# Decoder layer on one core: TensorE multiplies a tile of ones ahead of the first weights, and two key products instead of one stand ahead of the first transposes

## The chip, the core and the metric

One core of a Trainium2 chip runs the whole kernel as one launch. The core has five engines that run their own streams of instructions and wait for each other through semaphores: TensorE (products and transposes, into PSUM), VectorE, ScalarE, GpSimd, and SyncE, which here only starts transfers. The metric is the device time of one execution in microseconds, lower is better. A profile is one execution recorded instruction by instruction; its span runs from the first to the last recorded instruction.

## The reference

Everything is float32. `x` is 2 x 1024 tokens of 256 features. The layer is three blocks, each with a norm in front and a sum behind:

```python
x = x + attn(layernorm(x))                      # decayed linear attention, 16 heads of 16
x = x + xattn(layernorm(x), ctx, fside, mask)   # cross-attention, 16 heads of 64, 154 context rows
x = x + ffn(layernorm(x))                       # 8 experts, two per token, plus a shared one

def attn(x):                                    # cut
    q, k, v = split(x @ w_qkv, 3)
    q, k = elu(q) + 1, elu(k) + 1
    # for two decays a, b of each head: running sums over the tokens
    #   run[t] = decay * run[t-1] + (k * v)[t], and the same of k
    # out = q * run_kv / sum_over_head(q * run_k)
    return concat(out_a, out_b) @ w_out

def xattn(x, ctx, fside, mask):                 # cut
    q, k, v = x @ Wq + bq, ctx @ Wk + bk, ctx @ Wv + bv
    att = softmax(where(mask, -inf, q @ k.T / 8 * fside))
    return (att @ v) @ Wo + bo
```

The keys of the cross-attention, `ctx @ Wk + bk`, don't depend on `x` at all: they can be computed as soon as the context and the weights have landed.

## The kernel before

The 2048 tokens are treated as 16 tiles of 128, four tiles (512 tokens) to a chunk, so there are four chunks. The program is written engine by engine: in the block of each engine its instructions stand in the order in which they run, and there is no planner; the order of each list is the schedule. A semaphore is waited for where data passes from one engine to another. The eight banks of PSUM are handed out in turn (`bank.take`), and TensorE waits for a bank's last eviction before it fills it again.

The start of the kernel is what the change touches. The transfers are issued on two queues: SyncE's takes the first 512 tokens in two parts, the first half of `Wk` (keys 0 to 3), `w_qkv`, the next 512 tokens and so on; ScalarE's takes the identity, the constants, the context and small tensors. VectorE takes the statistics of the first chunk (L976, L978), GpSimd turns them into scale and shift (L1480 to L1485), and ScalarE (L766) and VectorE (L988) write the normalised chunk. TensorE transposes it with the identity as the moving operand (`turned`, L366, eight transposes to a chunk, two banks of four), ScalarE (L756) and, for the first chunk, VectorE (L1262) copy it out of PSUM, and TensorE projects it (`project`, L411, two products of 512 columns each, which a profile shows as four instructions since a float32 product is two). ScalarE takes the exponential and the positive part (L795, L796), VectorE makes phi = elu + 1 of them (L1008) and runs the decayed sums as scans (L1030).

Ahead of these first transposes TensorE has one piece of other work: `keys(0, 1)`, the key product of heads 0 and 1 (two products of 308 columns, L381), which ScalarE evicts with its bias (L775) between its norm and its copy of the transposes. The other six that follow the second chunk's transposes are `keys(1, 7)`; the eighth comes later. In ScalarE's list the same calls stand at the same places, since evictions must come in the order of the products.

The tile `ones` (128 x 128) is written by GpSimd as its first instruction of the kernel proper (L1534), with a semaphore behind it (`zeroed`, event "ones"); before the change TensorE reads it only much later, in `place` (L594), where it adds up counts over tokens.

Of the kernel before, what the change touches and what calls it, by code (L numbers as in the profile page):

```python
# [15 lines left out]
P = 128  # L16
# [144 lines left out]
def decoder(nc, A, xs, out):  # L161
    with ExitStack() as ctx:
        def sb(name, shape, dt=F32):
            return ctx.enter_context(nc.sbuf_tensor(name, shape, dt))
# [4 lines left out]
        def signal(name, events):  # L169
            return Signal(sem(name), events)  # L170

        pb = ctx.enter_context(nc.psum_tensor("pb", [P, 8, 512], F32))
# [6 lines left out]
        ones = sb("ones", [P, P])  # L179
# [126 lines left out]
        zeroed = signal("zeroed", ["ones", "cnt", "pad0", "pad1"])  # L306
# [46 lines left out]
        def _(e):  # L353
            w = Waits(e)

            def turned(k, c):
                for h in range(2):
                    u = bank.take(("xnT", k, c, h))
                    w.wait_ge(in_id, 32)
                    w.wait_ge(normed.sem, normed[k, c])  # L360
                    if (k, c) in SPLIT:
                        w.wait_ge(helped.sem, helped[k, c])
                    w.wait_ge(free[u.e], u.empty)
                    b2 = NORMS.index((k, c)) % 2
                    for i in range(4):
                        ins = e.transpose(pb[:, u.i, i * P:(i + 1) * P], xn[:, b2, i, h * P:(h + 1) * P], ident[:, :])  # L366
                    ins.then_inc(full[u.i], 1)
# [6 lines left out]
            def keys(lo, hi):  # L374
                for j in range(lo, hi):
                    u = bank.take(("key", j))
                    w.wait_ge(in_ctx, 16)
                    w.wait_ge(in_wk[j // 4], 16)
                    w.wait_ge(free[u.e], u.empty)
                    for k in range(2):  # L380
                        ins = e.matmul(pb[:, u.i, 0:PW], wk[:, k, j * P:(j + 1) * P], ctxT[:, k, :, 0:SK],  # L381
                                       start=(k == 0), stop=(k == 1))
                    ins.then_inc(full[u.i], 1)
# [236 lines left out]
                    if i == 0 and amid is not None:  # L620
                        amid()

            keys(0, 1)
            turned(1, 0)
            project(0, "k", 0, 2)
            scan_rest(0)
            turned(1, 1)
            keys(1, 7)
            for c in range(3):
                densum(c)  # L630
                project(c + 1, "k", 0, 2)
# [112 lines left out]
        def _(e):  # L744
            w = Waits(e)

            def turned(k, c):
                r = SLOT[k, c]
                n = NORMS.index((k, c))
                if n >= 3:  # L750
                    d = spent(NORMS[n - 3])
                    w.wait_ge(full[d.i], d.filled)
                for h in range(1 if n == 0 else 2):
                    u = bank["xnT", k, c, h]
                    w.wait_ge(full[u.i], u.filled)
                    e.copy(xnT[:, r, h, :], pb[:, u.i, :]).then_inc(free[u.i], 1)  # L756

            def normalise(k, c):
                n = NORMS.index((k, c))
                if n >= 2:  # L760
                    d = bank[("xnT", *NORMS[n - 2], 1)]
                    w.wait_ge(full[d.i], d.filled)
                    w.wait_ge(to_xs, 128 * sum(kc[0] == 3 for kc in NORMS[:n - 1]))
                w.wait_ge(rooted.sem, rooted[(k, c), 3])
                for i in range(2 if (k, c) in SPLIT else 4):
                    ins = e.activation(xn[:, n % 2, i, 0:D], x[:, 4 * c + i, :], ACT.Identity,  # L766
                                       bias=nm[:, n % 2, i:i + 1], scale=rs[:, n % 2, i:i + 1])
                ins.then_inc(*normed.next((k, c)))

            def keys(lo, hi):  # L770
                w.wait_ge(in_bqk, 16)
                for j in range(lo, hi):
                    u = bank["key", j]
                    w.wait_ge(full[u.i], u.filled)
                    e.activation(kT[:, :, j, :], pb[:, u.i, 0:PW].rearrange("p (b k) -> p b k", b=B), ACT.Identity,  # L775
                                 bias=bqk[:, 1, j:j + 1]).then_inc(free[u.i], 1)
# [87 lines left out]
            e.dma_start(selT, A["selT"]).then_inc(in_cst, 16)  # L864

            normalise(1, 0)
            keys(0, 1)
            turned(1, 0)
            w.wait_ge(in_cst, 48)
            e.activation(dec2[:, :, :], dec[:, :, :], ACT.Exp, scale=-1.0).then_inc(*decexp.next(0))  # L870
# [1 line left out]
            normalise(1, 1)  # L872
            scan(0, PHI[1:4])
            turned(1, 1)
            keys(1, 7)
            for c in range(3):
                scan(c + 1, PHI[0:1])
                if c == 0:
# [924 lines left out]
```

## Time and profile before

| | |
|---|---|
| time, median of 3 runs | 597.67 us (595.5 to 597.82) |
| the profiled execution, and its span | 597.44 us, 595.6 us |
| TensorE products, share of the span | 570.6 us, 96% |
| TensorE loads of weights | 435.1 us, 73% |
| VectorE | 441.6 us, 74% |
| ScalarE | 311.1 us, 52% |
| GpSimd | 231.7 us, 39% |

A row of the order of time has the start in us, the time busy, the engine (PE is TensorE's products, PEld its loads of weights, DVE VectorE, ACT ScalarE, POOL GpSimd, SPq the queue of SyncE), the line of the kernel, the operation, what it writes and reads, its shape and the count of instructions merged into the row; in brackets stands how long the engine was idle before it and what ended the idle time. TensorE's instructions overlap one another: the length of a single one holds its whole way through the array, so the pace is read from the starts, or from the length of a row of many.

### The profile page before, as it was taken

How to read it: one execution, taken by the hardware profiler on the slowest of the kernel's cores; microseconds unless marked ns; L12 is line 12 of the kernel's file. 1: busy time of each engine (PE TensorE's matmuls, PEld its weight loads, DVE VectorE, ACT ScalarE, POOL GpSimd, SP SyncE). 2: the span in 40 equal slices, each digit the busy share in tenths (PEclk: the TensorE clock that was granted, in tenths of full speed). 3: DMA queues.
4: the chain of work that ended last, by engine and by line, in shares of the span. 5: the costliest groups of instructions: out<-in, count | busy, mean ns of one | idle time of the engine just before them, and what ended most of it. 6: DMA issues, size and time to landing. Idle time of an engine off the chain costs nothing.

```text
span 595.6 us, 11035 instructions
## 1 busy us (share of the span) xinstructions
PE 570.6 (96%) x3625; PEld 435.1 (73%) x3625; DVE 441.6 (74%) x818; ACT 311.1 (52%) x984; POOL 231.7 (39%) x227
## 2 busy tenths in 40 slices
PE   4999999999999999999999999999999999999993
PEld 2556566788797978788787877878777777777772
DVE  3899999999795979949697599666575555555552
ACT  2533424368869795895968857615323232323220
POOL 1110110207581844386342862434264433343333
PEclk9999999999999999999999999999999999999998
DMA  8910004162650412315123247783544443433423
GB/s 304 350 70 1 1 1 162 52 213 96 252 188 25 150 66 85 137 63 190 61 86 129 71 136 206 267 314 89 162 107 80 63 64 57 68 63 65 65 34 35
DMA packets 36583, 68.91 MB, mean 116 GB/s; under 512 B 5152, under 2 KB 29440, under 8 KB 34048
## 3 DMA queue, kind: packets, MB, share of 16 engines
q1 hardware_dynamic: 28240, 58.13, 29.5%
q0 software_dynamic: 7152, 9.34, 9.4%
q10 hardware_dynamic: 1136, 0.73, 0.4%
q8 instruction: 30, 0.49, 0.4%
q14 instruction: 25, 0.20, 0.1%
HBM read 56.76 MB, written 15.38 MB: 121 GB/s over the span
## 4 chain that ended last, share of the span: by engine, by line
PE 49%; DVE 21%; issue 12%; DMA 9%; POOL 4%; ACT 2%; POOLq 1%; SPq 0%; DVEq 0%
DMA out_dram<-R 8%; PE pb L701 7%; DVE R L1030 6%; PE pb L470 6%; PE pb L570 6%; PE pb L605 6%; PE pb L520 5%; PE pb L536 4%; PE pb L487 4%; PE pb L721 3%; DVE R L1053 3%; PE pb L617 2%; DVE R L1008 2%; PE pb L540 1%; DVE R L1072 1%
## 5 line engine op out<-in xcount | busy, mean ns | idle before, releaser
L821 ACT ACTIVATE R<-R,mx 128x154 f32<-128x154 f32 x256 | 104.3, 414 | 0.0
L701 PE MATMUL pb<-R 128*128 x312 | 98.7, 459 | 0.0
L1591 POOL DMA_INDIRECT out_dram<-R x39 | 60.6, 1553 | 96.4 <-DMA out_dram<-R 63.1
L938 ACT ACTIVATE R<-R 128x352 f32<-128x352 f32 x39 | 19.4, 497 | 116.4 <-DVE R L1432 116.4
L701 PEld LDWEIGHTS pb<-R 128*128 128x128 f32 x312 | 56.2, 190 | 24.8
L470 PE MATMUL pb<-xnT,wq 128*128 128x256 f32 x256 | 58.0, 383 | 0.0
L721 PE MATMUL pb<-R 128*128 (+1 forms) x234 | 57.0, 380 | 0.0
L812 ACT ACTIVATE R<-pb,bq 128x256 f32<-128x256 f32 x64 | 30.1, 474 | 48.2 <-PE pb L470 48.2
L470 PEld LDWEIGHTS pb<-xnT,wq 128*128 128x128 f32 x256 | 47.8, 190 | 7.9 <-issue 1.2
L1505 POOL DMA_INDIRECT xs_dram<-xn,pos x32 | 32.2, 1005 | 50.5 <-DVE pos L1214 42.0
L833 ACT COPY R<-pb 128x512 f32<-128x512 f32 x80 | 40.8, 614 | 17.3 <-PE pb L520 17.2
L821 ACT ACTIVATION_READ_ACCUMULATOR R<-R,mx 128x1 f32 x256 | 49.2, 192 | 0.0
L1480 POOL TENSOR_TENSOR sd<-mv,cst 128x4 f32<-128x4 f32 x12 | 9.8, 815 | 99.9 <-DVE mv L978 99.8
L1109 DVE SCALAR_TENSOR_TENSOR R<-R 128x2464 f32<-128x2464 uint8 (+1 forms) x17 | 48.6, 2861 | 0.0
L1098 DVE TENSOR_TENSOR R<-pb,R 128x924 f32<-128x924 f32 (+1 forms) x48 | 45.2, 997 | 2.7 <-PE pb L487 2.0
L411 PE MATMUL pb<-xnT,R 128*128 128x512 f32 x96 | 45.0, 622 | 0.8 <-issue 0.8
L721 PEld LDWEIGHTS pb<-R 128*128 128x128 f32 (+1 forms) x234 | 41.6, 191 | 4.3 <-issue 0.2
L1116 DVE TENSOR_REDUCE mx<-R 128x16 f32<-128x2464 f32 (+1 forms) x17 | 43.6, 2565 | 0.4
L605 PE MATMUL pb<-xnT,sw 128*128 128x256 f32 (+1 forms) x192 | 43.5, 381 | 0.0
L570 PE MATMUL pb<-wo,R 128*128 128x256 f32 x192 | 42.5, 380 | 0.0
L570 PEld LDWEIGHTS pb<-wo,R 128*128 128x128 f32 x192 | 36.4, 190 | 5.4 <-issue 0.4
L605 PEld LDWEIGHTS pb<-xnT,sw 128*128 128x128 f32 (+1 forms) x192 | 34.2, 181 | 7.0 <-issue 0.8
(169 smaller groups left out, 1117.2 us busy)
## 6 DMA issues: line engine op xcount, KB each, us to landing
R<-in_fside_dram SPq DMA_DIRECT2D x16, 1232.0 KB, 5.6
R<-in_L_ffn_w_dram SPq DMA_DIRECT2D x16, 352.0 KB, 4.9
R<-xs_dram SPq DMA_DIRECT2D x39, 129.0 KB, 2.1
R<-in_mask_dram SPq DMA_DIRECT2D x16, 308.0 KB, 2.9
KV<-in_ebias_dram SPq DMA_DIRECT2D x2, 1440.0 KB, 10.4
out_dram<-x SPq DMA_DIRECT2D x4, 512.0 KB, 3.7
R<-in_L_ffn_w_dram SPq DMA_DIRECT2D x8, 256.0 KB, 4.3
out_dram<-in_x_dram SPq DMA_DIRECT2D x1, 1920.0 KB, 10.7
```

Of the source, the lines that this page charges most:

```text
L411: ins = e.matmul(pb[:, u.i, :], wqkv[:, k, col * P:(col + 1) * P], xnT[:, r, k, :], start=(k == 0), stop=(k == 1))
L470: ins = e.matmul(pb[:, u.i, 0:256], wq[:, k, j * P:(j + 1) * P], xnT[:, r, k, cols], start=(k == 0), stop=(k == 1))
L570: ins = e.matmul(pb[:, u.i, 0:D], oT[:, j, q * P:(q + 1) * P], wo[:, j, :], start=(j == 0), stop=(j == 7))
L605: ins = e.matmul(pb[0:mw, u.i, q * 256:q * 256 + 256], wm[:, k, lo:lo + mw], xnT[:, r, k, cols], start=(k == 0), stop=(k == 1))
L701: ins = e.matmul(pb[:, u.i, 0:F], xsT[:, s % 2, k, :], ew13[:, bass.ds(w_reg[s] * 1408 + q * 704 + k * F, F)], start=(k == 0), stop=(k == 1))
L721: ins = e.matmul(pb[:, u.i, 0:D], sT[0:mw, s % 2, m, :], ew2[0:mw, bass.ds(w_reg[s] * 768 + m * D, D)], start=(m == 0), stop=(m == 2))
L821: ins = e.activation(att[t % 3][:, h, :], att[t % 3][:, h, :], ACT.Exp, bias=mx[:, a4, 1, h:h + 1], accum_out=mx[:, a4, 2, h:h + 1])
L833: e.copy(pT[:, hf, 2 * k:2 * k + 2, :], pb[:, u.i, :].rearrange("p (i q) -> p i q", i=2)).then_inc(free[u.i], 1)
L1098: e.tensor_tensor(att[t % 3][:, 2 * lo:2 * hi, :].rearrange("p (r h) k -> p r h k", r=2), pb[:, u.i:u.i + 2, 0:n * SK].rearrange("p r (h k ...
L1109: e.scalar_tensor_tensor(out=att[t % 3][:, lo:hi, :], in0=mk[:, s, lo:hi, :], scalar=-BIG, in1=att[t % 3][:, lo:hi, :], op0=ALU.mult, op1= ...
L1116: e.tensor_reduce(mx[:, a4, 0, lo:hi], att[t % 3][:, lo:hi, :], AX.X, ALU.max).then_inc(*topped.next((t, hs, 0)))
L1591: e.indirect_dma_start(out=out, out_offset=bass.IndirectOffsetOnAxis(ap=xsl[:, s % NR, D:D + 1].bitcast(U32), axis=0), in_=sY[:, s % 4, :] ...
```

## The change

TensorE waits for the tile of ones and multiplies it by itself sixteen times, into a corner of bank 7 which nothing reads and which the next user of the bank overwrites. Then two key products instead of one come ahead of the first transposes, and five instead of six behind the second. ScalarE's evictions follow the same order.

```diff
@@ TensorE @@
-            keys(0, 1)
+            def idle_products():
+                w.wait_ge(zeroed.sem, zeroed["ones"])
+                for _ in range(16):
+                    e.matmul(pb[:, 7, 0:P], ones[:, :], ones[:, :], start=True, stop=True)
+
+            idle_products()
+            keys(0, 2)
             turned(1, 0)
             project(0, "k", 0, 2)
             scan_rest(0)
             turned(1, 1)
-            keys(1, 7)
+            keys(2, 7)
@@ ScalarE @@
             normalise(1, 0)
-            keys(0, 1)
+            keys(0, 2)
             turned(1, 0)
...
             turned(1, 1)
-            keys(1, 7)
+            keys(2, 7)
```

## Rows read from the trace of the kernel before

**Rows 1.** The page's first line: the span.
```profile
span 595.6 us, 11035 instructions
```

**Rows 2.** TensorE's waits, whole run: waiter, releaser, total us, times, longest.
```profile
PE pb L381 <- DMA R<-in_L_xattn_Wk_dram: 7.2, 1, 7.2
```

**Rows 3.** Chain of waits, first 60 us: start, us, what.
```profile
1.26 3.59 DMA x<-in_x_dram
...
10.11 1.94 PE pb L366 x8
12.04 0.83 issue
12.87 3.77 PE pb L411 x4
...
17.78 0.70 DVE R L1008
```

**Rows 4.** Stretches: bounds, length, busy time by engine, granted clock, DMA share, GB/s.
```profile
13.00:14.00 1.00, 1.00 (x2) 0.48 (x3) 0.93 (x5) 0.00 (x0) 0.00 (x0) 1.00 1.11 349
17.00:60.00 43.00, 42.44 (x240) 25.46 (x238) 41.49 (x56) 19.32 (x38) 2.07 (x4) 1.00 0.38 127
```

**Rows 5.** Order of time: TensorE's slow and fast pieces, and ScalarE behind projections.
```profile
7.23 2.39 PE L381 MATMUL pb<-R 128*128 128x308 f32 x4 [7.23 <-DMA R<-in_L_xattn_Wk_dram]
...
16.66 0.60 ACT L795 ACTIVATE R<-pb 128x512 f32<-128x512 f32 x1 [4.75 <-PE pb L411]
...
25.19 1.04 PE L366 MATMUL pb<-ident,xn 128*128 128x128 f32 x8
...
26.06 6.39 PE L381 MATMUL pb<-R 128*128 128x308 f32 x24
...
34.22 1.98 PE L411 MATMUL pb<-xnT,R 128*128 128x512 f32 x4
...
36.24 0.60 ACT L795 ACTIVATE R<-pb 128x512 f32<-128x512 f32 x1 [3.24 <-PE pb L411]
```

**Rows 6.** Order of time, TensorE's loads of weights in the first projections.
```profile
16.42 0.34 PEld L411 LDWEIGHTS pb<-xnT,R 128*128 128x128 f32 x1 [0.52 <-issue]
...
17.03 0.19 PEld L411 LDWEIGHTS pb<-xnT,R 128*128 128x128 f32 x1 [0.28 <-issue]
```

**Rows 7.** Order of time, the other engines' work around the first projection.
```profile
0.73 0.20 POOL L1534 MEMSET ones<- 128x128 f32 x1 [0.29 <-POOLq L1793]
...
9.91 0.50 ACT L775 ACTIVATE KV<-pb,bqk 128x308 f32<-128x308 f32 x1
...
12.08 0.69 DVE L1262 COPY xnT<-pb 128x512 f32<-128x512 f32 x1 [2.43 <-PE pb L366]
...
12.69 0.42 DVE L976 BATCH_NORM_STATS2 st<-x 128x6 f32<-128x256 f32 x1
...
15.28 0.16 DVE L1002 TENSOR_SCALAR bq<-bqk 128x8 f32<-128x8 f32 x1
```

**Rows 8.** Ones as weights; stretches of transposes with products behind (timeline, line, chain).
```profile
L594 PE MATMUL pb<-gt,ones x8: 276/276/276, 246.8 to 415.3; 128*128 128x32 f32 x8
...
322.03 0.39 PE L594 MATMUL pb<-gt,ones 128*128 128x32 f32 x2
...
401.56 1.06 PE L366 MATMUL pb<-ident,xn 128*128 128x128 f32 x8 [1.12 <-DVE xn L988]
402.46 1.46 PE L617 MATMUL pb<-sw,wq 128*128 128x256 f32 x6
...
175.45 3.49 PE pb L520 x32
178.94 1.88 PE pb L536 x16
```

**Rows 9.** Transfer of the second 512 tokens: its issue; KB and us to landing.
```profile
2.78 0.49 SPq L1624 DMA_DIRECT2D x<-in_x_dram x1
...
x<-in_x_dram SPq DMA_DIRECT2D x1, 512.0 KB, 8.8
```

## The prediction, made before the changed kernel ran

> **What bounds the kernel now.** I read the page first, then TensorE's waits, the chain of waits over the first 60 us, the stretches, and the instructions in order of time with the loads of weights beside them. The page gives the profiled span, 595.6 us [rows 1]; that execution took 597.44 us, so 1.84 us lie around the span. TensorE has one long wait in the whole run: 7.2 us at its very start, for the first key weights [rows 2]. The chain shows what sets the time there, and it is another thing than these weights: the first tokens land at 4.85 and go through the norm, the transposes start at 10.11 and take 1.94, then 0.83 for the copy out of PSUM, then 3.77 for the first projection, and at 17.78 VectorE starts its first phi [rows 3]. From there VectorE is the limit: it works 41.49 of the 43 us from 17 to 60 [rows 4]. So an earlier phi moves everything behind it, and nothing else in the first 17 us counts.
>
> Two of the links are slow because of TensorE's pace. Eight transposes take 1.94 us at 10.11 and 1.04 at 25.19; the four instructions of a projection bring ScalarE its input 3.79 us after their start at 12.87 (16.66), and 2.02 after it at 34.22 (36.24) [rows 5]. That is 1.2 GHz against 2.4. The load of weights at 16.42 takes 0.34, the one at 17.03 takes 0.19 [rows 6]: the clock rose between them, and TensorE had worked without a break from 12.87. Before that it had worked from 7.23 to 9.62 and 10.11 to 12.05, with breaks of 0.49 and 0.82, and stayed slow. The granted clock reads 1.00 in the slow stretch too [rows 4], so in this trace I go by the pace, not by that column.
>
> **The change, part by part.** (1) Sixteen products of the tile of ones, from when GpSimd has written it: 0.73 plus 0.20 [rows 7], so from about 1.0 us. No row shows when TensorE could have started; a later start shifts the end below by as much. A float32 product is two records: one call with ones as the stationary side gives L594 x2, together 0.39 us, of which the last takes 0.276, so 0.114 from one to the next at full clock [rows 8]. At half clock I take twice that, 0.228; the slow transposes give 1.94 / 8 = 0.243 with their tail inside [rows 3], so the value is no guess. There are 32 records: all slow they take 7.3 us and end at 8.3; all fast 3.65 us and end at 4.65. They run without a break, as the work behind 12.87 did, so I expect the clock to rise on the way and take the middle: 16 records slow (to 4.65), 16 fast, the end at 6.5. The weights land at 7.2, so these products cost nothing and leave a break of about 0.7 us.
>
> (2) The key products: eight instructions instead of four stand ahead of the transposes. At full clock 24 take 6.39, that is 0.266 each [rows 5], so 2.13 for eight: from 7.23 to 9.36, before the transposes can start at 10.11 (they wait for the norm). At half clock four take 2.39 [rows 5], eight 4.8, and the transposes would start at 12.0, 1.9 later. With the clock up it is free; cover is 0.75 us. The ones may end as late as 10.11 - 2.13 = 7.98 before anything is late.
>
> (3) The transposes: 1.04 instead of 1.94, a gain of 0.90, end at 11.15. ScalarE has a second key eviction in front of its half of the copy: its first begins at 9.91 and takes 0.50 [rows 7], so two last to 10.91 and its copy is done near 11.5. VectorE's copy of the other half starts 0.03 behind the transposes and takes 0.69 [rows 7]: it ends at 11.87, later, so the second eviction is hidden by 0.37. The projection starts 0.10 after, at 11.97 (12.87 before).
>
> (4) The projection: 2.02 instead of 3.79 until ScalarE starts, a gain of 1.77; ScalarE at 13.99. ScalarE takes 17.78 - 16.66 = 1.12 until phi [rows 3, 5], so phi starts at 15.11 instead of 17.78. Sum: 0.90 + 1.77 = 2.67.
>
> (5) What is late next: VectorE itself, with the statistics of the second 512 tokens and the decays, from 12.69 to 15.44 [rows 7]. They follow the copy, so they move by 0.90 to 14.54, and phi finds VectorE free with 0.57 to spare. These tokens land at 2.78 + 8.8 = 11.58 [rows 9], and are wanted at 11.79; each 0.1 that they come later than 12.36 costs 0.1.
>
> (6) One key product less behind the second transposes: four records, 1.06 us of TensorE near 26 to 32. VectorE is the limit there, so I count nothing. At most these 1.06 us could count, if TensorE were late for the sums of the first denominators.
>
> The transfers of later stages start when SyncE sees a product or an eviction done, so they move along; those that start by themselves are all issued in the first 27 us, for work that comes later. Nothing is moved past a DMA issue on any queue, and no wait is added but that for the ones; behind it on TensorE stand only the key products, which wait longer anyway.
>
> Sum by the profiled execution: 597.44 - 2.67 = 594.77. It lies 0.23 under the median of the runs shown (597.67), so I forecast 595.0.
>
> A rule of the Trainium skill speaks against step 4: "TensorE: Matmul & The Clock Gate", Part 4 (PE-mode transpose), says that transposes do not count as work for the clock. By it the stretch between the key products and the projection would count as idle, and the sum would stand or fall with whether the clock lasts through it. What rows show is this. In the changed kernel that stretch goes from 9.36 to 11.97, 2.6 us with nothing but eight transposes. At 401.56 TensorE had idled 1.12 and then did eight transposes, and the products behind them came six in 1.46, full pace; at 175.45 it did nothing but transposes for 3.49, and the 16 products behind took 1.88, as everywhere [rows 8]. So the clock outlasts such a stretch, and the trace doesn't bear the rule out as a loss.
>
> **Rivals.** *The clock falls back.* The break before the weights, the 0.75 us behind the key products and the 0.82 of the copy add up, and the projection runs slow again. For it: breaks of 0.49 and 0.82 kept the clock down at the start. Against it: the stretches of rows 8, in which it was up already and stayed. Then only the 0.90 of the transposes is gained: 596.8. By the rule of the skill above this would be the likely course.
>
> *The ones hold TensorE (slower).* If each ones record waited for its own load of weights instead of overlapping it, a record costs 0.19 + 0.114 = 0.30 at full clock and 0.34 + 0.228 = 0.57 at half [rows 6, 8]. With the clock up at 4.65 as above, six are done by then and 26 take 7.8: the end is 12.4, the key products end at 14.5, and the transposes are 4.4 late. With 2.67 back from the clock the kernel is 1.7 slower: 599.4. It decides from a mean of (7.98 - 1.0) / 32 = 0.218 a record. For it: all 32 use the same tile, and there are only 1.5 us between my 6.5 and 7.98 (were all slow, the end at 8.3 would cost 0.3). Against it: L594 has ones as its weights too and went at 0.114 with the load inside.
>
> *Nothing is left of it.* In some runs the clock may rise early already, and the median gains little: 597.4. For it: one of the three runs took 595.5, 2.2 less than the others, about the size of the gain. Against it: the two others and the profiled execution, 597.82, 597.67 and 597.44, are the slow start that I read here.
>
> **How the numbers follow.** Forecast 0.70, the fall-back 0.12, the ones in the way 0.08, nothing left 0.10. The likeliest case's own range is 594.3 (part 6 counts in part) to 595.6 (tokens late, or the clock up a little after 7.2). The lower end goes to 593.3, since a run can lie 2.2 lower, as one of the three did, and a median may catch part of that; the upper takes in the fall-back and nothing left: 597.4. That leaves out the slower case and little else. About 0.5%, 3.0 us, is what a measurement of this kernel can tell from no change: faster is under 594.7, slower above 600.7 by that bound. My gain of 2.67 lies just inside it. Of the forecast's 0.70 half falls under 594.7 by the scatter of the runs: faster 0.35. The slower case at 599.4 is itself inside the bound unless its pace is worse; I give slower 0.06. Same 0.59.
>
> **What would show it.** TensorE busy from about 1.0; 32 records whose pace halves between 4 and 8; eight key records at 0.27 from 7.2; transposes still starting at 10.11 but done in about 1.05; ScalarE's first exponential near 14.0, VectorE's first phi near 15.1, and every later landmark 2.7 earlier. The forecast is wrong if key records at 0.51 reach past 10.1, if the transposes start later than 10.2, if the loads of weights of the first projection take 0.34, or if the 2.7 at phi has shrunk by 60 us.

## The result, and the profile after

Over 15 runs of each kernel the median went from 597.67 us (595.2 to 597.86) to 595.04 (594.8 to 596.78). The ratio of the times is 0.9971, 95% interval 0.9962 to 0.9981: faster, clear of the measurement, by 0.29% on the mean and 0.44% on the medians, within the half per cent named in the prediction. Mean and median differ because the runs of either kernel lie at two levels; what makes them is looked for below.

The profiled execution took 594.97 us with a span of 593.2, 2.4 less than before. The page, its first line and that of the engines:

```profile
span 593.2 us, 11099 instructions
PE 572.0 (96%) x3657; PEld 438.7 (74%) x3657; DVE 441.3 (74%) x818; ACT 310.8 (52%) x984; POOL 231.6 (39%) x227
```

There are 64 instructions more: 32 products and 32 loads of weights of the ones. The order of time over the first 16 us (TensorE, ScalarE, VectorE), which answers [rows 5, 7]:

```profile
0.99 5.32 PE L626 MATMUL pb<-ones 128*128 128x128 f32 x32 [0.99 <-POOL cnt L1541]
...
7.90 2.31 PE L381 MATMUL pb<-R 128*128 128x308 f32 x8 [1.59 <-DMA R<-in_L_xattn_Wk_dram]
...
10.21 0.90 ACT L781 ACTIVATE KV<-pb,bqk 128x308 f32<-128x308 f32 x2
...
10.40 1.06 PE L366 MATMUL pb<-ident,xn 128*128 128x128 f32 x8 [0.19 <-ACT xn L772]
...
14.85 0.16 DVE L1008 TENSOR_SCALAR bq<-bqk 128x8 f32<-128x8 f32 x1
```

The ones end at 6.31, the weights land near 7.9 in this execution, the eight key records take 2.31 and are out of the way 0.19 before the transposes, and these take 1.06 instead of 1.94. The chain of waits, which answers [rows 3]:

```profile
1.26 3.89 DMA x<-in_x_dram
...
12.30 1.97 PE pb L411 x4
14.29 0.60 ACT R L801
...
15.41 0.70 DVE R L1014
```

The ones' records by themselves, shortest, median and longest in ns (the long ones are those at half pace):

```profile
L626 PEld LDWEIGHTS pb<-ones x32: 192/193/334, 1.0 to 5.9; 128*128 128x128 f32 x32
```

In the chain the first projection takes 1.97 instead of 3.77, and phi starts at 15.41 instead of 17.78: 2.37 earlier, the whole of the 2.4 by which the span is shorter. The waits of TensorE over the whole run, which answer [rows 2], have another one at their head; the line under them is the same wait in the profile of before:

```profile
PE pb L429 <- DVE R L1059: 1.7, 2, 1.3
PE pb L381 <- DMA R<-in_L_xattn_Wk_dram: 1.6, 1, 1.6
```

```profile
PE pb L429 <- DVE R L1053: 0.6, 2, 0.4
```

TensorE now waits 1.3 us ahead of the first sums of the denominators (L429), and 0.4 within them; before, it waited 0.6 in all, none of its two waits over 0.4. The longer wait costs nothing by itself, since VectorE is the limit there, but it turns up again.

### The profile page after: what moved, and what is told of

It reads as the page before. It is cut to its first block, busy times and chain, and to the rows that moved or that the text cites. A ratio compares the mean times of both kernels' runs of the same rounds, so it can differ in the third digit from the quotient of the medians.

```text
span 593.2 us, 11099 instructions
## 1 busy us (share of the span) xinstructions
PE 572.0 (96%) x3657; PEld 438.7 (74%) x3657; DVE 441.3 (74%) x818; ACT 310.8 (52%) x984; POOL 231.6 (39%) x227
## 4 chain that ended last, share of the span: by engine, by line
PE 51%; DVE 21%; issue 13%; DMA 7%; POOL 3%; ACT 2%; POOLq 1%; SPq 0%; DVEq 0%
PE pb L707 7%; DMA out_dram<-R 6%; DVE R L1036 6%; PE pb L470 6%; PE pb L570 6%; PE pb L605 6%; PE pb L520 5%; PE pb L536 4%; PE pb L487 4%; PE pb L727 4%; PE pb L617 3%; DVE R L1059 3%; PE pb L582 2%; DVE R L1014 2%; PE pb L540 1%
## 5 line engine op out<-in xcount | busy, mean ns | idle before, releaser
L411 PE MATMUL pb<-xnT,R 128*128 128x512 f32 x96 | 43.0, 600 | 0.8 <-ACT xnT L762 0.8
L1430 DVE TENSOR_TENSOR R<-pb,KV 128x352 f32<-128x352 f32 x39 | 20.5, 525 | 25.9 <-PE pb L707 23.7
```

Of the source, the lines that this page charges most:

```text
L411: ins = e.matmul(pb[:, u.i, :], wqkv[:, k, col * P:(col + 1) * P], xnT[:, r, k, :], start=(k == 0), stop=(k == 1))
```

## The experiments

The theory after the comparison: what counts is TensorE's pace at the first transposes and the first projection, and nothing else of the change. Its rivals: that the second key product matters by itself; that some later thing makes the runs of both kernels lie at two levels. (Of the 15 runs of the changed kernel eleven lie at 594.8 to 595.3, with a mean granted clock of 0.994 to 0.996 over the whole run, and four at 596.3 to 596.8 with 0.992.)

**The ones alone.**

```diff
-            keys(0, 2)      # both engines
+            keys(0, 1)
...
-            keys(2, 7)
+            keys(1, 7)
```

> The ones alone, with one key product ahead of the transposes as before. If the clock is all that matters: the transposes take about 1.05 us and the first projection brings ScalarE its input 2.0 us after its start, phi starts near 15.1 to 15.4, and the common time is 594.9, as with the whole change; the break between the key product and the transposes grows from 0.2 to about 1.3 us, which may let the clock fall in more runs (596.5). If the second key product is what keeps the clock up until the transposes: most runs at 596.5 or above, and loads of weights of 0.34 us in the first projection.

Median 594.78 of 12 runs (594.64 to 596.47), ratio to before 0.9971 (0.9959 to 0.9982). Order of time of TensorE, and then phi in the chain of waits:

```profile
0.99 6.47 PE L626 MATMUL pb<-ones 128*128 128x128 f32 x32 [0.99 <-POOL cnt L1541]
...
10.20 1.07 PE L366 MATMUL pb<-ident,xn 128*128 128x128 f32 x8 [1.60 <-ACT xn L772]
...
30.02 0.65 PE L429 MATMUL pb<-R 128*32 128x128 f32 x16 [0.30 <-DVE R L1059]
```

```profile
15.20 0.70 DVE R L1014
```

TensorE idles 1.60 between the key product and the transposes and is still at full pace behind it. The ones bring the whole gain; the second key product adds none. The same 32 records of ones took 5.32 in the profile of the change and take 6.47 here: the clock rises at one time or another within them. Two of the 12 runs lie near 596.4 with a clock of 0.992, as in the change.

**The second key product alone.**

```diff
-            idle_products()
             keys(0, 2)
```

> The second key product alone, no ones. If the clock is what matters: eight key records at 0.51 to 0.6 us from 7.2 to 7.9 end at 11.4 to 12.1, the transposes start there instead of at 10.1 to 10.4, and phi comes at 18.0 (projection fast) to 19.8 (slow) instead of 17.8: 597.9 to 599.7, slower than before by 0.3 to 2.0. If the second key product gains by itself (less work behind the second transposes, longer unbroken work): 595 to 596.5.

Median 596.70 of 12 (595.42 to 598.29), ratio 1.0002 (0.9989 to 1.0015). The profiled execution was the slowest of them, 598.29; order of time, and then the projection and phi in the chain of waits:

```profile
8.58 4.45 PE L381 MATMUL pb<-R 128*128 128x308 f32 x8 [8.58 <-DMA R<-in_L_xattn_Wk_dram]
12.81 1.88 PE L366 MATMUL pb<-ident,xn 128*128 128x128 f32 x8
```

```profile
15.52 1.97 PE pb L411 x4
...
18.63 0.70 DVE R L1013
```

The eight key records run at half pace and push the transposes from 10.1 to 12.8. That is step 2's price with the cover gone, here 2.7 instead of 1.9: the weights also landed 1.3 later than in the profile of before, while the eight records took somewhat less than the 4.8 reckoned there. But TensorE worked without a break from 8.58, the clock was up by the end of the transposes, and the projection is fast. Over the runs it is no change, and not the loss that was expected (597.9 to 599.7): in the profiled one loss and gain do not cancel, and how the faster ones went no trace shows.

**Eight products of ones instead of sixteen.**

```diff
-                for _ in range(16):
+                for _ in range(8):
```

> Eight products of ones instead of sixteen, the rest as in the change: 16 records, about 3.5 us at half clock, done near 4.5, and a break of 2.7 to 3.4 us until the weights. If unbroken work right up to the weights is needed: key records at 0.51 again, transposes near 12, 597.9 to 599.7 as without the ones. If any early work is enough: 594.9 as with sixteen.

Median 596.95 of 12 (595.4 to 599.38), ratio 1.0006 (0.999 to 1.0022). Order of time of TensorE, and then one stretch (granted clock third from the end):

```profile
8.24 3.88 PE L381 MATMUL pb<-R 128*128 128x308 f32 x8 [3.47 <-DMA R<-in_L_xattn_Wk_dram]
11.92 1.20 PE L366 MATMUL pb<-ident,xn 128*128 128x128 f32 x8
```

```profile
8.00:12.00 4.00, 3.75 (x9) 2.48 (x10) 0.73 (x2) 1.61 (x3) 0.74 (x2) 0.60 1.06 380
```

TensorE idled 3.47 behind the short row of ones. The key products began fast, then the clock fell (0.60 is the mean of a stretch that begins fast and goes on slow) and came back at the transposes. So the median lies between the two that were expected, 594.9 and 597.9 or more. Early work that ends this long before the weights gains nothing over the runs.

**Thirty-two products.**

```diff
-                for _ in range(16):
+                for _ in range(32):
```

> Thirty-two products of ones instead of sixteen: 64 records. With a rise near 4.3 they end at 9.7, the key products at 11.8, the transposes start 1.4 late: 596.3. With a late rise (7.8) they end near 11.5, the transposes start 3.2 late: 598. So a median of 596.3 to 597.5 if TensorE being held is what costs; 594.9 if the ones' number does not matter, or if they overlap with the keys.

Median 597.09 of 12 (596.29 to 597.89), ratio 1.0007 (0.9995 to 1.002). Order of time of TensorE:

```profile
0.99 9.62 PE L626 MATMUL pb<-ones 128*128 128x128 f32 x64 [0.99 <-POOL cnt L1541]
10.45 2.24 PE L381 MATMUL pb<-R 128*128 128x308 f32 x8
12.52 1.04 PE L366 MATMUL pb<-ident,xn 128*128 128x128 f32 x8
```

Too many ones hold TensorE: the transposes start 2.1 later than in the change, and the whole gain is gone. So sixteen lie between a row too short and a row too long.

**Ones up to the weights, and ahead of the projection.** 22 instead of 16 products first, and three more behind the transposes:

```diff
-            idle_products()
+            idle_products(22)
             keys(0, 2)
             turned(1, 0)
+            idle_products(3)
             project(0, "k", 0, 2)
```

> 22 products of ones ahead of the keys, which end near 7.6 when the clock rises at 4.3, and three more between the transposes and the projection (0.65 us in a break of 0.83). If the runs of the changed kernel at 596.5 with a mean clock of 0.992 are those in which the clock fell back in one of these breaks: every run at 594.8 to 595.1, mean clock 0.995. If they have another cause: some 4 of 15 remain at 596.5. If the ones get in the way in runs in which the clock rises late: some runs at 595.5 to 597 with the transposes late.

Median 595.5 of 12 (594.64 to 596.43), ratio 0.9981 (0.9969 to 0.9993). Three runs still lie at 596.0 to 596.4 with a clock of 0.992, so filling the breaks of the first 12 us does not end the falls. The profiled execution was one of the three. Its stretches (granted clock third from the end), its order of time on TensorE, and VectorE's one wait from 20 to 60 us:

```profile
30.00:32.00 2.00, 1.60 (x33) 1.03 (x34) 1.93 (x6) 0.00 (x0) 0.00 (x0) 1.00 1.57 447
32.00:34.00 2.00, 2.00 (x4) 0.80 (x3) 1.90 (x7) 0.00 (x0) 0.75 (x3) 0.52 0.33 125
34.00:36.00 2.00, 2.00 (x6) 1.05 (x4) 2.00 (x3) 1.04 (x2) 1.32 (x2) 0.62 0.00 0
```

```profile
29.98 0.64 PE L429 MATMUL pb<-R 128*32 128x128 f32 x16 [1.33 <-DVE R L1060]
31.02 0.64 PE L429 MATMUL pb<-R 128*32 128x128 f32 x16 [0.40 <-DVE R L1060]
31.60 3.32 PE L411 MATMUL pb<-xnT,R 128*128 128x512 f32 x4
```

```profile
DVE R L1079 <- PE pb L440: 1.0, 1, 1.0
```

There it is: behind the break of 1.33, two short rows of narrow products (32 columns of weights) with 0.40 between them, the clock falls to half at 32; the next projection takes 3.32 instead of 1.98, the division's products (L440) come late, and VectorE waits 1.0 for them, where in the profile of the changed kernel it waits for nothing from 17 to 60. From phi on this execution is 1.2 longer than most others (table below). It is the only profile that caught such a fall; that the runs of the change near 596.4 lose at the same place is a conclusion from their equal mean clock, 0.992, and the next experiment tests it.

**Ones in that break.** The change, and five products into the sums' own bank before they start:

```diff
+                    for _ in range({0: 5}.get(j, 0) if c == 0 else 0):
+                        e.matmul(pb[:, u.i, 256:256 + P], ones[:, :], ones[:, :], start=True, stop=True)
                     w.wait_ge(qks.sem, qks[c, j // 2])
```

> The change, and five more products of ones (ten records of 0.109, 1.1 us) ahead of the first sums of the denominators, into their own bank before they start: they fill most of the break of 1.33 us that the changed kernel has there at 28.9. If the runs of the changed kernel near 596.4 are those in which the clock falls behind that break: all but few runs at 594.8 to 595.1, mean clock 0.995. If they have another cause: 3 or 4 of 12 remain near 596.4. If the products delay the sums: every run 0.2 to 1 above 594.9.

Order of time of TensorE:

```profile
28.79 1.28 PE L428 MATMUL pb<-ones 128*128 128x128 f32 x10
30.20 0.64 PE L431 MATMUL pb<-R 128*32 128x128 f32 x16
```

Twelve runs, 594.86 to 596.08, none with a clock under 0.994: no fall, where a third, as in the change, would be four. The gain is not seen in the mean, 595.36 (595.38 for the change in its own series): the common level is 0.3 higher here. In the profiled execution the second 512 tokens landed late, as step 5 said they might, but phi still started at 15.47, 0.06 behind that of the change, and the span is 593.3. What is longer is the time outside the span: 2.1 us there, and 1.96 on the mean of the twelve against 1.80 in the runs of the change, which is half of the 0.3. Whether the chip or the five products raised the level stays open.

**The ones without the second key product, and ones in the breaks.** One key product leaves 0.30 ahead of the sums instead of 1.33, and five and three products go into the breaks around the transposes:

```diff
-            idle_products()
-            keys(0, 2)
+            idle_products(16)
+            keys(0, 1)
+            idle_products(5)
             turned(1, 0)
+            idle_products(3)
             project(0, "k", 0, 2)
...
-            keys(2, 7)
+            keys(1, 7)
```

> The ones without the second key product, and ones in the breaks instead: five products behind the one key product (1.1 of a break of 1.6 us) and three between the transposes and the projection (0.65 of 0.83). The six keys behind the second transposes leave 0.3 instead of 1.33 ahead of the first sums. If the breaks are what lets the clock fall: all runs at 594.6 to 595.0. If the ones in the breaks delay the transposes or the projection: up to 0.3 above, or more where the clock rises late.

Twelve runs, 594.91 to 595.52, some of them above the 594.6 to 595.0 expected but none near 596.4. Then this and the change side by side on one chip:

> The ones without the second key product and with ones in the breaks, once more. If the breaks are the cause of the falls: all runs within 594.8 to 595.5 and none at a mean clock of 0.992; its mean 0.1 to 0.5 below that of the change. If its evenness was luck: 2 to 4 of 12 near 596.4.

> The change once more, beside the version with the ones in the breaks, on one chip. If the clock falls behind the break ahead of the first sums in some of its runs: about a quarter of the runs near 596.4 with a mean clock of 0.992, the others at 594.8 to 595.3, mean near 595.4.

The change: 594.81 to 595.28 in seven runs, 596.12 to 596.77 in five, and these five are the ones with a clock of 0.992; mean 595.62, ratio 0.9981 (0.9968 to 0.9994). With ones in the breaks: all twelve from 594.78 to 595.51, mean 595.12, ratio 0.9971 (0.996 to 0.9983). In 24 runs it had no fall; the change had nine in 27. It is the better kernel by 0.5 us on the mean of that series and by nothing against the good runs of the change; the two intervals against before overlap. It differs from the change in two ways, the shorter wait ahead of the sums and the ones around the transposes, and these runs do not part them: the ones alone, with the shorter wait and nothing around the transposes, still had two low clocks in 12.

**The kernel before, twice more.**

> The kernel before, for another profile. Its runs lie at two levels, near 597.4 and near 595.4. If the clock's rise makes the difference: in a run near 595.4 the loads of weights of the first projection take 0.19, phi starts 1.8 or more earlier than 17.8; in one near 597.4 they take 0.34 and phi starts near 17.8. If something later makes it: phi near 17.8 at either level.

> As the run ahead of it, one more profile of the kernel before: phi near 17.8 at 597.4, or near 15.9 at 595.4, if the clock's rise is what parts the two levels.

Both were runs of the low level, 595.77 and 595.72. The chain of waits of the first, and phi in that of the second:

```profile
10.34 1.94 PE pb L366 x8
...
13.11 1.97 PE pb L411 x4
...
16.22 0.70 DVE R L1008
```

```profile
16.11 0.70 DVE R L1008
```

The transposes are slow as in [rows 3], but the clock is up when the projection starts: 1.97 instead of 3.77, and phi at 16.2 and 16.1 instead of 17.78, which is 1.6 and 1.7 earlier and a little less than the 1.8 expected. So before the change the clock rose in some executions ahead of the first projection and in others within it, and with the same time behind phi (table below) that makes the two levels. With the change it was up ahead of the transposes in both of its profiles, which also saves 0.88 there.

**Transposes and the clock.** 80 transposes of the identity between the key products and the first transposes:

```diff
             keys(0, 2)
+            w.wait_ge(in_id, 32)
+            for _ in range(80):
+                e.transpose(pb[:, 7, 0:P], ident[:, :], ident[:, :])
             turned(1, 0)
```

> The change with 80 transposes of the identity (8.7 us at 0.109) between the two key products and the first transposes, so some 8.5 us slower than the change in any case. If transposes do not count as work for the clock: it falls within them, their pace goes to 0.217, the loads of the projection behind them take 0.34, and it is slower by more, up to 17 us. If they count: pace 0.109 to the end, projection loads at 0.19, about 603.5.

One run, 603.13. Order of time of TensorE:

```profile
9.64 8.90 PE L632 MATMUL pb<-ident 128*128 128x128 f32 x80
18.37 1.04 PE L366 MATMUL pb<-ident,xn 128*128 128x128 f32 x8
20.24 10.54 PE L411 MATMUL pb<-xnT,R 128*128 128x512 f32 x24 [0.83 <-ACT xnT L765]
```

80 in 8.90 is 0.111 each to the last, and the 24 products of the projections behind them take 0.44 each. Nothing but transposes for almost 10 us, and the clock stayed up; behind 3.47 us of idling it had fallen (eight products, above).

**What ties them together** is the start of phi against the span (us, one profiled execution each):

| kernel | phi starts | span | span less phi |
|---|---|---|---|
| before, [rows 3] | 17.78 | 595.6 | 577.8 |
| before, the two others | 16.22, 16.11 | 594.0, 593.9 | 577.8, 577.8 |
| the change | 15.41 | 593.2 | 577.8 |
| ones alone | 15.20 | 593.1 | 577.9 |
| second key product alone | 18.63 | 596.5 | 577.9 |
| eight ones | 17.06 | 594.8 | 577.7 |
| thirty-two ones | 17.50 | 595.3 | 577.8 |
| 80 transposes more | 23.35 | 601.3 | 577.9 |
| the change again | 15.42 | 593.2 | 577.8 |
| ones in the break ahead of the sums | 15.47 | 593.3 | 577.8 |
| ones around the transposes, twice | 15.41, 15.41 | 593.4, 593.5 | 578.0, 578.1 |
| ones up to the weights (clock falls at 32) | 15.16 | 594.2 | 579.0 |

Whatever happened ahead of phi, 577.7 to 578.1 us follow; only the one with a fall behind phi has more, 579.0.

## Why the prediction was right, and where not

The forecast of 595.0 is the median measured, 595.04, and its chain of steps up to phi is the one that the traces show. But 595.0 is the time of the good runs. That the medians of both kernels are those of the levels that the sum compares, so that they differ by 2.63 where the means differ by 1.6, was luck: it hangs on ten of 15 runs before and eleven of 15 after. Two things that the prediction had as nothing or as a rival shape the mean: the falls behind phi and the early rise before the change.

- *Part 1, the ones.* Forecast: a start near 1.0, the end at 6.5 by the middle of two bounds. Measured: 0.99 to 6.31. A single load of weights takes 0.192 at full pace and 0.334 at half, and yet 32 records took 5.32: the loads overlap, and the slower rival (each record waits for its load) fell: 0.166 a record against its point of decision, 0.218. The middle was a guess that the one profile came near to. In the other profiles with sixteen products the row took 5.26 to 6.47, so it ended by 7.46, still short of 7.98. The row of 32 products ends at 10.6, past 7.98, and costs what it delays.
- *Part 2, the key products.* 2.31 for eight with their tail, free as forecast; the weights landed 0.7 later than in the profile of before, so of 0.75 cover 0.19 was left.
- *Part 3.* 1.94 became 1.06: 0.88 instead of 0.90. But the transposes started 0.29 later, at 10.40, because the first tokens landed at 5.15 instead of 4.85. By the prediction's own sign (a start after 10.2) this step missed, though the key products that the sign was meant for were out of the way. No part had a term for the tokens: their landing scatters (the norm's first statistics start at 4.87 in the profile of before, 5.17 in that of the change, and 4.80 to 5.18 in the others).
- *Part 4.* 3.77 became 1.97, a gain of 1.80 against the 1.77 of the sum. At phi the whole is 2.37 against 2.67, the difference being the tokens.
- *Part 5.* VectorE was free at 15.01 (14.85 and 0.16), 0.40 ahead of phi: as said, with less to spare.
- *Part 6 was wrong.* One key product less behind the second transposes was counted as nothing, or as a gain of at most 1.06. It opens the break of 1.33 ahead of the first sums (0.30 with the ones alone). Behind that break and the narrow products the clock fell in the one profile that caught a fall, and no fall came in twelve runs with the break filled; nine of the 27 runs of the change had the low mean clock and lost about 1.4. That the break is needed for a fall is not shown, as the ones alone had two low clocks in 12 with 0.30. And the second key product gains nothing: the ones alone do as well.
- *The rival of the falling clock* had the right mechanism at the wrong place: in no profile did the clock fall between key products and projection, where even 1.60 of idling and 10 us of transposes left it up, but in one it fell 20 us later. That its 596.8 lies near the 596.3 to 596.8 of the fallen runs is luck, as it was the price of another place. The rule of the Trainium skill that stood beside it ("TensorE: Matmul & The Clock Gate", Part 4 (PE-mode transpose): transposes do not count as work for the clock) is contradicted here for float32: 80 transposes at 0.111 each held it.
- *The rival that nothing is left* was right for a third of the runs of before: there the clock rose early by itself, and the change gains 0.6 instead of 2.67. I had counted it as one case for all runs instead of a share of them. Of the 15 runs, ten lay near 597.7 (2.7 above the good runs of the change) and five near 595.6 (0.6 above); 2.7 x 2/3 + 0.6 x 1/3 = 2.0, less 4/15 x 1.4 = 0.4 for the falls, is the mean gain of 1.6 (596.99 to 595.38).

What stays open: where the two runs of the ones alone near 596.4 lost, as the break ahead of the sums was only 0.30 in its profiled execution; and why the version with the break ahead of the sums filled sat 0.3 higher.

## What to carry to other kernels

Where TensorE waits for its first data and the first chain then runs through it at half clock, products of any tile that exists without a transfer can bring the clock up for free, if they last until shortly before the real work and end before the chain needs the engine: here 8 products (a break of 3.47) were too few, 32 too many, and behind sixteen, with breaks up to 2.09, the clock stayed up. Look then for what else the change moves: taking one product away opened an idle break in front of thin work, and the clock can fall behind one. And where times lie at two levels, count the gain level by level, not from the one execution that was profiled.

## What the runs showed of the hardware that was not expected

- The granted clock in the profile reads 1.00 in stretches at half pace at the start [rows 4], while the later falls show in it (0.52 at 32 to 34 us); the pace and the load of a float32 tile of 128 x 128 as weights (0.334 against 0.192) tell the two levels apart there.
- The same break can pass or cost: behind 1.33 idle, 0.64 of narrow products, 0.40 idle and 0.64 more, the clock fell to half in one profile and stayed at full in that of the change; nine of 27 runs of the change had the mean clock of the one that fell, 0.992. Behind 3.47 idle ahead of the key products it fell within them.
- The clock came up by the end of slow work that ended in transposes (8.58 to 14.7 without a break), and 80 transposes at a stretch held it. Within the same row of 32 ones records it rose earlier or later: the row took 5.26 to 6.47.
